# The front of a softmax-attention phase in half-width steps, with the shift right behind six early scores

**Trace summary.** How to read it: one execution, slowest core, us unless ns; L and a number is a source line. 1 busy time by engine, 2 the same in 40 slices (tenths; PEclk the granted TensorE clock), 3 DMA queues, 4 the chain that set the end, 5 groups by cost and what they waited for, 6 DMA issues and landing times. The chain is left out here.

```text
span 327.0 us, 6518 instructions; the slowest of 8 cores (324.6 to 327.0 us)
## 1 busy us (share of the span) xinstructions
PE 298.5 (91%) x2557; PEld 166.9 (51%) x2591; DVE 214.6 (66%) x486; ACT 207.4 (63%) x371; POOL 102.1 (31%) x147
## 2 busy tenths in 40 slices
PE   5899978999999998999978997899999998899996
PEld 3638643332323443777764885333232354477775
DVE  6695675698895064966573825479889416687555
ACT  2275122868898639998932120378789853999891
POOL 6144328598983013122121042500101001121211
PEclk9997999999999999999995879999999999999999
DMA  4329700000000000000000000000000000000001
GB/s 116 52 69 233 230 0 2 2 0 2 0 3 0 2 2 1 2 0 2 2 3 0 2 0 2 0 2 0 2 1 2 2 0 1 2 2 0 2 3 32
DMA packets 11665, 6.37 MB, mean 19 GB/s; under 512 B 3146, under 2 KB 10612, under 8 KB 11636
## 3 DMA queue, kind: packets, MB, share of 16 engines
q1 hardware_dynamic: 11636, 5.97, 7.2%
HBM read 5.70 MB, written 0.26 MB: 18 GB/s over the span
## 5 line engine op out<-in xcount | busy, mean ns | idle before, releaser
L1070 DVE TENSOR_REDUCE s_mx<-s_raw 128x2 f32<-128x1024 f32 x64 | 75.5, 1221 | 12.5 <-PE s_raw L1226 12.1
L1150 ACT ACTIVATE s_prob<-s_low 128x512 f32<-128x512 f32 x128 | 67.2, 603 | 6.9 <-PE s_low L1259 6.4
L1458 DVE TENSOR_TENSOR e_h_lo<-e_h_full,e_h_hi 128x512 bf16<-128x512 f32 x48 | 32.7, 691 | 27.7 <-ACT e_h_full L1561 27.6
L1554 ACT ACTIVATE e_h_hi<-e_hid,m_b 128x512 bf16<-128x512 f32 x64 | 47.5, 742 | 3.9 <-PE e_hid L1580 2.5
L1561 ACT ACTIVATE e_h_full<-e_hid,m_b 128x512 f32<-128x512 f32 x64 | 47.5, 743 | 0.0
L1594 PE MATMUL e_yps<-m_w_hi,e_h_hi 128*128 128x128 bf16 x232 | 41.5, 219 | 1.4 <-POOL e_h_lo L1639 1.4
L1596 PE MATMUL e_yps<-m_w_hi,e_h_lo 128*128 128x128 bf16 x232 | 41.5, 219 | 0.0
L1595 PE MATMUL e_yps<-m_w_lo,e_h_hi 128*128 128x128 bf16 x232 | 41.5, 219 | 0.0
L1639 POOL TENSOR_TENSOR e_h_lo<-e_h_full,e_h_hi 128x512 bf16<-128x512 f32 x16 | 18.6, 1160 | 69.7 <-ACT e_h_full L1561 69.7
L1259 PE MATMUL s_low<-s_q,s_k 32*128 32x512 bf16 x128 | 37.9, 380 | 1.5 <-ACT s_q L1140 1.4
L1279 PE MATMUL s_av<-s_prob,m_v_wide 128*32 128x256 f32 x448 | 35.7, 390 | 0.2
(11 more groups left out here) (365 smaller groups left out, 551.8 us busy)
## 6 DMA issues: line engine op xcount, KB each, us to landing
w_raw<-in_L_ffn_W SPq DMA_DIRECT2D x16, 256.0 KB, 6.8
m_x<-in_L_attn_x SPq DMA_DIRECT2D x1, 256.0 KB, 2.9
mx_phases<-in_L_attn_pos_phases SPq DMA_DIRECT2D x1, 256.0 KB, 4.7
out_x<-m_x SPq DMA_DIRECT2D x1, 256.0 KB, 2.3
m_w_g<-in_L_attn_Wg SPq DMA_DIRECT2D x1, 128.0 KB, 3.2
mx_w_raw<-in_L_ffn_weight SPq DMA_DIRECT2D x1, 64.0 KB, 2.6
m_w_pv<-in_L_attn_Wpv SPq DMA_DIRECT2D x1, 64.0 KB, 2.8
m_w_mk<-in_L_attn_Wk SPq DMA_DIRECT2D x1, 64.0 KB, 3.4
```

The lines of the kernel that those rows point to most:

```text
L1070: dve.tensor_reduce(mx[:, i, h:h + 2], raw[raw_turn(m) % 2][:, :, :], AX.X, ALU.max, negate=True)\
L1150: act.activation(prob[:, prob_slot(g, i) + first + place, :], low[low_turn(m, place) % 3][:, :], ACT.Exp)\
L1458: dve.tensor_tensor(h_lo[:, e % SETS, c, :], h_full[:, c, :], h_hi[:, e % SETS, c, :], ALU.subtract)\
L1554: act.activation(h_hi[:, e % SETS, c, :], hid[n % 4][:, :], ACT.Gelu_apprx_tanh, bias=m.b1[:, e, c:c + 1])
```

**Starting point.**

| what | value |
|---|---|
| time, median of 3 runs | 329.82 us (329.47 to 330.03) |
| the profiled execution | 328.94 us; span of its slowest core 327.0 us (cores 324.6 to 327.0) |
| TensorE (PE) busy | 298.5 us, 91% |
| VectorE (DVE) busy | 214.6 us, 66% |
| ScalarE (ACT) busy | 207.4 us, 63% |
| GpSimd (POOL) busy | 102.1 us, 31% |
| row maxima, L1070, x64 | 75.5 us busy, 1221 ns each |
| exponentials, L1150, x128 | 67.2 us busy, 603 ns each |
| PE granted clock, every window asked for between 50 and 131 us and between 205 and 280 us | 1.00 |

**Reference program.**

```python
h = _layernorm(x, ln1_g, ln1_b)
q = (h @ Wq).reshape(Bb, Ss, H, Dh)          # H = 16 heads, Dh = 8, Ss = 512 (taken whole per core)
k = (h @ Wk).reshape(Bb, Ss, H, Dh)
v = (h @ Wv).reshape(Bb, Ss, H, Dh)
scores = jnp.einsum('bqhd,bkhd->bhqk', q, k) / jnp.sqrt(jnp.float32(Dh))
attn = jax.nn.softmax(scores, axis=-1)
ctx = jnp.einsum('bhqk,bkhd->bqhd', attn, v).reshape(Bb, Ss, Dd)
x = x + ctx @ Wo
...
x = x + 0.5 * _L1_ffn_ref(x, ...)            # softmax phase 1
x = x + _L1_attn_ref(...)                    # linear attention between them
x = x + 0.5 * _L1_ffn_ref(x, ...)            # softmax phase 2
```

**Change tried.**

- The transposed h, the Q projection, its high and low parts and the expansion of the first query group are made in two halves of 256 tokens with signals and banks of their own; the K projection is issued in two halves but is copied whole.
- TensorE's program order at the front is written out: raw scores 0 to 5 are placed between the expansions and the V projection, the shift of the first half follows raw scores 5, and the loop starts at t = 2. The `keep_busy` matmuls of t = -2 to 2 are gone, those behind the transposes are two in place of four.
- The V projection is split and placed behind raw scores 2 and 3. ScalarE copies V after its first q2 copy.
- The `Exp` that loads the table stands at the head of ScalarE's program.

```diff
--- before.py
+++ after.py
@@ -919,18 +919,20 @@
         z_done = signal("z_done", NT)
         centred_done = signal("centred")
         y_done = signal("y_done")
-        ht_ps = signal("ht_ps")
-        ht_done = signal("ht_done")
+        ht_ps = signal("ht_ps", 2)
+        ht_done = signal("ht_done", 2)
         k_ps = signal("k_ps")
-        q_ps = signal("q_ps")
+        q_ps = signal("q_ps", 2)
         v_ps = signal("v_ps")
         v_done = signal("v_done")
-        k_parts_done = signal("k_parts", 2)
-        q_parts_done = signal("q_parts", 2)
+        k_high_done = signal("k_high")
+        k_low_done = signal("k_low")
+        q_high_done = signal("q_high", 2)
+        q_low_done = signal("q_low", 2)
         k1_ps = signal("k1_ps", NG)
-        q1_ps = signal("q1_ps", NG)
+        q1_ps = signal("q1_ps", NG + 1)
         k1_done = signal("k1", NG)
-        q1_done = signal("q1", NG)
+        q1_done = signal("q1", NG + 1)
         s1_ps = signal("s1_ps", STEPS)
 
         raw_taken = signal("raw_taken", STEPS + NG + 1)
@@ -993,7 +995,11 @@
         last_turned = [raw[1][:, 0, 0:HALF], raw[0][:, 1, 0:HALF]]
         mid_bank = [low[0][:, 0:HALF], av[:, 0:HALF]]
         out_bank = [raw[0][:, 0, 0:HALF], low[2][:, 0:HALF]]
-        h_bank, k_out, q_out = raw[0][:, 0, :], raw[0][:, 1, :], raw[1][:, 0, :]
+        EARLY = S // 2
+        EARLY_HALVES = (slice(0, EARLY), slice(EARLY, S))
+        h_bank, k_out = (raw[0][:, 0, 0:EARLY], av[:, 0:EARLY]), raw[0][:, 1, :]
+        q_out = (raw[1][:, 0, 0:EARLY], raw[1][:, 1, 0:EARLY])
+        first_q_bank = (low[1][:, 0:EARLY], low[2][:, 0:EARLY])
 
         @block.gpsimd
         def _(pool):
@@ -1057,11 +1063,10 @@
                     dve.tensor_scalar(z[:, i, :], m.x[:, i, :], mv[:, i, 0:1], rs[:, 1, i:i + 1],
                                       ALU.subtract, ALU.mult).then_inc(z_done.sem, 1)
 
-            def low_parts(ps, bank, parts, done):
-
-                dve.wait_ge(ps.sem, ps.at())
-                dve.wait_ge(done.sem, done.at(1))
-                dve.tensor_tensor(parts[:, 1, :], bank, parts[:, 0, :], ALU.subtract).then_inc(done.sem, 1)
+            def low_part(bank, parts, own, high, low_one, n):
+
+                dve.wait_ge(high.sem, high.at(n))
+                dve.tensor_tensor(parts[:, 1, own], bank, parts[:, 0, own], ALU.subtract).then_inc(low_one.sem, 1)
 
             def row_max(m):
                 g, half, i, first = step(m)
@@ -1081,8 +1086,9 @@
                                   ALU.mult).then_inc(raw_taken.sem, 1)
 
             norm_x()
-            low_parts(k_ps, k_out, k_parts, k_parts_done)
-            low_parts(q_ps, q_out, q_parts, q_parts_done)
+            low_part(k_out, k_parts, slice(0, S), k_high_done, k_low_done, 1)
+            for c, own in enumerate(EARLY_HALVES):
+                low_part(q_out[c], q_parts, own, q_high_done, q_low_done, c + 1)
             for t in range(-AHEAD, TURN_AT[-1] + 1):
                 if t + AHEAD < STEPS:
                     row_max(t + AHEAD)
@@ -1127,8 +1133,13 @@
                 act.wait_ge(k1_ps.sem, k1_ps.at(g + 1))
                 act.activation(k1[:, g, :], k_bank, ACT.Identity, bias=m.max_rows[:, 0:1])\
                     .then_inc(k1_done.sem, 1)
-                act.wait_ge(q1_ps.sem, q1_ps.at(g + 1))
-                act.activation(q1[:, g, :], q_bank, ACT.Copy).then_inc(q1_done.sem, 1)
+                if g == 0:
+                    for c, own in enumerate(EARLY_HALVES):
+                        act.wait_ge(q1_ps.sem, q1_ps.at(c + 1))
+                        act.activation(q1[:, 0, own], first_q_bank[c], ACT.Copy).then_inc(q1_done.sem, 1)
+                else:
+                    act.wait_ge(q1_ps.sem, q1_ps.at(g + 2))
+                    act.activation(q1[:, g, :], q_bank, ACT.Copy).then_inc(q1_done.sem, 1)
 
 
 
@@ -1154,22 +1165,20 @@
                 act.wait_ge(av_part.sem, av_part.at(NT * (g + 1)))
                 act.activation(av_s[:, :], av[:, :], ACT.Copy).then_inc(avs_done.sem, 1)
 
-            act.wait_ge(ht_ps.sem, ht_ps.at())
-            act.activation(h_t[:, :], h_bank, ACT.Identity, bias=m.ln1_b[:, 0:1], scale=m.ln1_g[:, 0:1])\
-                .then_inc(ht_done.sem, 1)
+            act.activation(warm[:, :], m.half_pi[:, :], ACT.Exp, scale=-1.0)
+            for c, own in enumerate(EARLY_HALVES):
+                act.wait_ge(ht_ps.sem, ht_ps.at(c + 1))
+                act.activation(h_t[:, own], h_bank[c], ACT.Identity, bias=m.ln1_b[:, 0:1], scale=m.ln1_g[:, 0:1])\
+                    .then_inc(ht_done.sem, 1)
 
             act.wait_ge(k_ps.sem, k_ps.at())
-            act.activation(k_parts[:, 0, :], k_out, ACT.Copy).then_inc(k_parts_done.sem, 1)
-            act.wait_ge(q_ps.sem, q_ps.at())
-            act.activation(q_parts[:, 0, :], q_out, ACT.Copy).then_inc(q_parts_done.sem, 1)
-            take_rows(0)
-            act.wait_ge(v_ps.sem, v_ps.at())
-            act.activation(m.v_wide[:, :, :, 0:DH], av[:, :].rearrange("p (t h d) -> p t h d", t=NT, d=DH), ACT.Copy)\
-                .then_inc(v_done.sem, 1)
-            for g in range(1, NG):
+            act.activation(k_parts[:, 0, :], k_out, ACT.Copy).then_inc(k_high_done.sem, 1)
+            for c, own in enumerate(EARLY_HALVES):
+                act.wait_ge(q_ps.sem, q_ps.at(c + 1))
+                act.activation(q_parts[:, 0, own], q_out[c], ACT.Copy).then_inc(q_high_done.sem, 1)
+            for g in range(NG):
                 take_rows(g)
 
-            act.activation(warm[:, :], m.half_pi[:, :], ACT.Exp, scale=-1.0)
             for t in range(STEPS + SHIFTED_LAG):
                 if t in COPY_AT:
                     take_values(COPY_AT.index(t))
@@ -1177,6 +1186,10 @@
                     exponentials(t - SHIFTED_LAG)
                 if t % PAIRS_IN_HALF == SHIFT_AT and t < STEPS:
                     to_q2(t // PAIRS_IN_HALF)
+                if t == SHIFT_AT:
+                    act.wait_ge(v_ps.sem, v_ps.at())
+                    act.activation(m.v_wide[:, :, :, 0:DH], av[:, :].rearrange("p (t h d) -> p t h d", t=NT, d=DH),
+                                   ACT.Copy).then_inc(v_done.sem, 1)
             act.wait_ge(av_first.sem, av_first.at())
             act.activation(av_s[:, 0:HALF], last_av[0], ACT.Copy).then_inc(avs_done.sem, 1)
             for c in range(2):
@@ -1192,10 +1205,10 @@
 
         @block.tensor
         def _(pe):
-            def expand(g):
+            def expand_keys(g):
 
                 if g == 0:
-                    pe.wait_ge(k_parts_done.sem, k_parts_done.at())
+                    pe.wait_ge(k_low_done.sem, k_low_done.at())
                 else:
 
                     pe.wait_ge(k1_done.sem, k1_done.at(g))
@@ -1203,10 +1216,25 @@
                     last = pe.matmul(k_bank, m.sel_k[:, part, g, :], k_parts[:, part, :],
                                      start=(part == 0), stop=(part == 1))
                 last.then_inc(k1_ps.sem, 1)
-                if g == 0:
-                    pe.wait_ge(q_parts_done.sem, q_parts_done.at())
-                else:
-                    pe.wait_ge(q1_done.sem, q1_done.at(g))
+
+            def own_values(c):
+
+                for i in range(2 * c, 2 * c + 2):
+                    last = pe.matmul(av[:, i * P:(i + 1) * P], h_t[:, i * P:(i + 1) * P], m.w_v[:, :],
+                                     start=True, stop=True)
+                return last
+
+            def first_queries(c):
+
+                pe.wait_ge(q_low_done.sem, q_low_done.at(c + 1))
+                for part in range(2):
+                    last = pe.matmul(first_q_bank[c], m.sel_q[:, part, 0, :], q_parts[:, part, EARLY_HALVES[c]],
+                                     start=(part == 0), stop=(part == 1))
+                last.then_inc(q1_ps.sem, 1)
+
+            def expand_queries(g):
+
+                pe.wait_ge(q1_done.sem, q1_done.at(g + 1))
                 for part in range(2):
                     last = pe.matmul(q_bank, m.sel_q[:, part, g, :], q_parts[:, part, :],
                                      start=(part == 0), stop=(part == 1))
@@ -1217,7 +1245,9 @@
                 g, half, i, first = step(m)
                 if m % 8 == 0:
                     pe.wait_ge(k1_done.sem, k1_done.at(g + 1))
-                    pe.wait_ge(q1_done.sem, q1_done.at(g + 1))
+                    pe.wait_ge(q1_done.sem, q1_done.at(g + 2 if g else 1))
+                elif m == NT // 2:
+                    pe.wait_ge(q1_done.sem, q1_done.at(2))
                 turn = raw_turn(m)
                 if turn >= 2:
                     pe.wait_ge(raw_taken.sem, raw_taken.at(turn - 1))
@@ -1299,19 +1329,37 @@
             keep_busy(7, spare_bank)
             for i in range(NT):
                 pe.wait_ge(z_done.sem, z_done.at(i + 1))
-                last = pe.transpose(h_bank[:, i * P:(i + 1) * P], z[:, i, :], m.ident[:, :])
-            last.then_inc(ht_ps.sem, 1)
-            keep_busy(4, spare_bank)
```

(49 more changed lines are left out.)

**Forecast.** Front bound by a chain through all engines to the first raw scores, then row maxima and waits between; later TensorE. Gain 2.6 us a phase, 5.2 for both, less 0.4, giving 325.0 us, range 323.5 to 327.5.

**Outcome.** The edit saved 1.7% of the run time.

The changed kernel takes 324.14 us (median of 4 runs, 323.71 to 324.69) against 329.64 us of the kernel before on the same chip: ratio 0.9834, 95% interval 0.9816 to 0.9853, so 4.8 to 6.1 us less.

What follows compares the result with a forecast made beforehand.

Steps and rivals of the forecast that it cites:

- TensorE sets the rest of a phase, so a gain of the front is kept: Later in each softmax phase: TensorE, 38.33 of 40 us busy with unchanged order, passes the front's gain on to the rest.
- First term: Chain from the h copy to the first raw scores, 5.73 us before: working in halves saves an estimated 1.35 us.
- Second term: First row maximum to shift, 7.46 us before: four back-to-back maxima 4.9, split and shift start 0.8; saves 1.7 us.
- The smaller of the two leads counts: Front of each phase: shift and exponentials 3.0 us sooner, VectorE's seventh maximum 2.6 sooner; 2.6 us a phase counts.
- 0.4 us off for GpSimd's weight splits in phase 1: Deduction of 0.4 us from the summed gain, for GpSimd's weight splits in phase 1 and small waits.
- Moving the table load gives nothing of its own: ScalarE's table load of 1.28 us: moving it gains nothing by itself, since it lay beside idle time.
- The way to the other side, the clock: Front without fillers: TensorE's clock falls, costing about 4 us a phase against 2.6 gained, 332.5 us; slower given 0.06.

**Why the prediction was right, and where it was wrong.**

It said 325.0 us (323.5 to 327.5), faster with 0.88; measured were 324.14 us against 329.64, a gain clear of noise (95% interval of the ratio 0.9816 to 0.9853). A phase below is a softmax phase, measured on all cores from the first statistics of x to the first statistics of the attention's result; fillers are the `keep_busy` matmuls.

**The main cause.** Both softmax phases became 2.39 us shorter, 68.10 to 65.71 us (one core's phase 1 apart, whose clock was still low on entry), and all of it came from the time up to the first exponential, which starts 16.6 us into phase 2 in place of 19.2. Two things did it. With the half-width steps alone a phase took 66.98 us (1.12 less): the first row maximum starts about 1.1 us sooner. With the new order alone (fillers gone, expansions and V moved, table load at the front) it took 66.61 us (1.49 less): the maxima run nearly back to back and the shift stands behind the sixth step of raw scores with no filler ahead of it. The two overlap by 0.2 us. Within the new order it is the fillers that had held the shift: with them alone taken out of the kernel before, first maximum to shift took 5.99 us in place of 7.46, before the clock fell.

**TensorE sets the rest of a phase, so a gain of the front is kept: right.** PE is busy 38.32 of 40 us there after the change, 38.33 before, and 2.39 of the 2.59 us by which exponentials start sooner reached the end of the phase.

**First term, 1.35 us from the halves: nearly right.** The chain from the h copy to the first raw scores went from 5.73 us to 4.48, with the second half's h copy starting where the whole one did (3.56 us into the phase, 3.55 before), and the first scores came 1.24 us sooner. Half a copy does not cost half: 0.56 us against 0.78 for h and 0.38 against 0.60 for Q. The Trainium skill, page "ScalarE: Activation LUTs", section "What ACT_TABLE_LOAD costs", gives an activation without pointer operands as 186 ns plus 0.833 ns per element of a row; by that a row of 256 takes 0.40 us and one of 512 takes 0.61, and the trace agrees with 0.38 and 0.60.

**Second term, 1.7 us from the maxima and the shift: the step that was mis-sized.** It gave 1.02 us: first maximum to shift went from 7.46 to 6.44. Four maxima take 4.99 us, as forecast within 0.1. But the split and the start of the shift were given 0.8 us and took 1.45 (214.63 to 216.08), so the shift comes 2.27 us sooner and not 3.0. The split was done at 215.23; what the shift waited for was ScalarE's copy of the last query expansion, which ended at 215.94, since that expansion stands in TensorE's one queue behind the fifth step of raw scores. Where this copy was done early (the kernel before with the fillers alone taken out) the shift started 0.05 us behind the split in place of 0.85. With the two halves of the V projection each moved further back in TensorE's queue, behind the fourth and the sixth step of raw scores, this time stayed at 1.45 us; the move closed a gap of 0.28 us in the maxima, so the shift came 0.37 us nearer to the first maximum and the phase was 0.38 us shorter. The prediction had counted VectorE's and GpSimd's work and not the queue that feeds them. No run has the last query expansion further ahead, so what an earlier one would give is open.

**"The smaller of the two leads counts", 2.6 us: not borne out, and near the result by luck.** VectorE's seventh maximum came 2.2 us sooner and not 2.6 (with the 1.22 us for each maximum that the prediction uses, its own sum would give 2.5), the shift 2.27 us, and the phase gained 2.39, more than either. The path that counted runs through TensorE: the fillers between the shift and the first shifted scores went as well, so from the shift to those scores it is 1.29 us in place of 1.61, which the prediction had not counted. That makes 1.25 + 1.02 + 0.32 = 2.59 us for the first exponential; 0.20 of it is lost in the next six steps, 0.15 of this in the first, where TensorE now waits for ScalarE's copy of V.

**0.4 us off for GpSimd's weight splits in phase 1: wrong.** Phase 1, with the splits, and phase 2, without them, are equal to 0.03 us in both kernels. The phase's lead was put 0.2 us too high, twice, and the deduction 0.4 us too high; that the two errors cancel is luck: 5.2 less 0.4 was 4.8, and twice 2.39 is 4.8. What was measured beyond that, 5.5 in the middle, is not explained by the phases and lies within the spread of what lies around them.

**"Moving the table load gives nothing of its own": wrong.** This was read from the old timeline, where the load of 1.28 us lay in a stretch of 3.6 us between ScalarE's last expansion copy and its first copy of shifted queries, q2 (217.78 to 221.39), 2.1 us of it idle. In the new order that stretch is 0.78 us. With the load back in its old place phase 2 was 0.57 us longer, and in phase 1 TensorE, waiting 0.99 us for q2 in place of 0.37, dropped to its lower clock on all eight cores: the kernel took 346.8 us. With four empty matmuls put into that wait the same kernel took 325.6 us (on another chip, where the kernel before takes the same 329.5). Moving the load spares the new order both losses, of time and of clock.

**The way to the other side, the clock: a real one that the change escapes, and priced far too low.** The prediction named a fall of TensorE's clock for want of fillers and put it at 4 us a phase, 332.5 us in all. The kernel before with the fillers alone taken out, one edit, took 352.8 us. Of the changed kernel's own parts, the one edit of the table load costs over 20 us. The price was taken as if the lower clock lasted for the front alone; in these two kernels it lasted from about 7 to over 50 us of phase 1. Without the fillers, phase 1 was 1.3 to 14 us longer and phase 2 1.6 to 2.4, so the 4 us a phase is off on both sides. In the changed kernel itself the granted clock is 1.00 from phase 1's first scores to its end and all through phase 2, on all eight cores. Real work (raw scores, expansions, V) stands where the fillers stood: behind the first raw scores no wait of TensorE is longer than 0.46 us. That this is why its clock holds is argued, not shown, as one wait of 0.92 us stands ahead of the first raw scores and no fall is seen after it. The Trainium skill, page "TensorE: Matmul & The Clock Gate", section "What's actually happening", states that the throttled state is the default and activity lifts it; the fall behind a wait, and its absence once the wait was filled, agree with it. The 34 us at a granted clock of 0.50 with TensorE busy 34.00 of 34 us, in the kernel with the table load back, do not, and the measurement decides.

**What to carry to other kernels.**

Before pricing a new order, take each side task that "lies in idle time" and ask how much of that idle time is left in the new order: a load of 1.28 us was free in a gap of 3.6 us and cost 0.57 us a phase, and the clock, in one of 0.78. Count not only the engine whose work bounds the front but the in-order queue that feeds it. When fillers go out, look at every wait of TensorE that they covered: a wait of 0.99 us in phase 1 cost over 20 us here, and four empty matmuls in it gave them back. To compare variants that differ by tenths of a microsecond, measure the phase that changed from landmark to landmark on all cores, as it repeats to 0.03 us where the kernel's time does not repeat to 0.5. And ask of each experiment which interval it shortened: V's move gained the forecast 0.38 us, but not at the wait that it was meant to explain.

**What the runs showed of the hardware that was not expected.**

- The lower clock does not end when TensorE is busy again: with the table load back, core 1 shows a granted clock of 0.50 from 65 to 99 us with PE busy 34.00 of 34 us, and full clock only from about 101.6 us; two cores of the same execution came back after 6.8 us, two after 54.6. Why they differ is open.
- The same wait does not always bring the fall: in that kernel phase 2 has the same waits as phase 1, 0.46 us ahead of the shift and 0.99 us behind it, yet the granted clock stays at 1.00 and the phase takes 66.28 us on all eight cores. In the kernel before with the fillers alone out, it fell in both phases on all eight. And the changed kernel has a wait of 0.92 us ahead of its first raw scores that no fall follows. So the length of one wait is not the rule by itself; what is, was not settled.
- A table load costs 1.28 us and no more where ScalarE was idle or had just ended a copy: in the changed kernel the next instruction starts 0.01 us behind its end (202.43 to 202.44), and with the load in its old place it starts 0.02 us behind the end of a copy and is followed within 0.01. The Trainium skill, page "ScalarE: Activation LUTs", section "What ACT_TABLE_LOAD costs", adds a drain to 2.66 us for a switch; the load's own 1283 ns agree, the drain does not show here, and the measurement decides.
